# A later outer product, and ScalarE's plain copies of the first expert's values

**Profiler page.** One profiled execution on the slowest core, in us unless ns is written; L12 is line 12 of the kernel. 1 busy time (PEld: TensorE's weight loads), 2 busy tenths in 40 slices (PEclk: granted clock), 3 DMA queues, 4 the chain that ended last, 5 costly groups with the idle time before them and its releaser, 6 DMA issues.

```text
span 291.0 us, 5164 instructions; the slowest of 8 cores (288.7 to 291.0 us)
## 1 busy us (share of the span) xinstructions
PE 262.2 (90%) x1933; PEld 201.5 (69%) x1933; DVE 211.5 (73%) x522; ACT 126.3 (43%) x360; POOL 56.4 (19%) x55
## 2 busy tenths in 40 slices
PE   8888799998799999999994998999859989999996
PEld 6566586547665557989573777886646788867795
DVE  2658977938377547967889678677996776796773
ACT  2155265832369983021791440327814304277100
POOL 4313006991100000120013222100133121000000
PEclk9899999999799999999996899999968999999999
DMA  6995000000007511000570200006602000065200
GB/s 157 320 329 205 0 2 0 3 0 2 0 0 164 132 34 42 2 0 2 124 171 3 72 0 2 0 0 160 136 3 74 0 0 2 23 160 133 72 2 18
DMA packets 7561, 18.57 MB, mean 64 GB/s; under 512 B 1072, under 2 KB 4592, under 8 KB 7280
## 3 DMA queue, kind: packets, MB, share of 16 engines
q1 hardware_dynamic: 7536, 18.24, 23.3%
HBM read 17.81 MB, written 0.43 MB: 63 GB/s over the span
## 4 chain that ended last, share of the span: by engine, by line
PE 58%; DVE 26%; issue 6%; ACT 5%; POOL 3%; POOLq 0%; ACTq 0%; DVEq 0%
PE bank L1170 15%; PE bank L191 5%; PE bank L1117 5%; DVE all_states L476 4%; PE bank L1119 4%; PE bank L1118 4%; PE bank L809 3%; DVE mixer_vaug L1284 3%; PE bank L1143 3%; PE bank L793 2%; DVE all_turned_place L1330 2%; PE bank L973 2%; PE bank L1156 2%; PE bank L616 2%; DVE mixer_probs L1322 1%
## 5 line engine op out<-in xcount | busy, mean ns | idle before, releaser
L1284 DVE COPY_PREDICATED mixer_vaug<-moe_onehot,bank 128x512 f32<-128x512 uint32 x64 | 45.4, 730 | 18.3 <-PE bank L1119 18.2
L1170 PE MATMUL bank<-all_pack_moe_o,all_turned_place 128*128 128x128 f32 x352 | 44.7, 278 | 1.4 <-DVE all_turned_place L1330 0.9
L1170 PEld LDWEIGHTS bank<-all_pack_moe_o,all_turned_place 128*128 128x128 f32 x352 | 41.5, 192 | 3.4 <-DVE all_turned_place L1330 1.7
L191 PE MATMUL bank<-all_clock_rows 128*128 128x256 bf16 x275 | 38.6, 289 | 1.1 <-POOL all_clock_rows L239 1.1
L1330 DVE TENSOR_TENSOR all_turned_place<-moe_masks,mixer_probs 128x512 f32<-128x512 bf16 x44 | 31.5, 739 | 8.7 <-PE bank L1170 8.3
L1117 PE MATMUL bank<-all_experts_high,moe_n_high 128*128 128x512 f32 x64 | 31.0, 484 | 3.0 <-DVE mixer_vaug L1284 2.9
L191 PEld LDWEIGHTS bank<-all_clock_rows 128*128 128x128 bf16 x275 | 26.9, 103 | 9.6 <-issue 2.9
L1215 ACT ACTIVATE mixer_probs<-mixer_probs,moe_minus_max 128x128 f32<-128x128 f32 x64 | 28.3, 443 | 5.1 <-DVE moe_minus_max L1296 5.0
L1224 ACT ACTIVATE all_turned_place<-bank,moe_top_gate 128x256 f32<-128x256 f32 x64 | 23.4, 417 | 14.5 <-PE bank L1143 14.1
L476 DVE TENSOR_TENSOR_SCAN all_states<-all_decay,all_states 128x256 f32<-128x256 f32 x32 | 26.0, 855 | 0.5
L174 POOL TENSOR_TENSOR all_rstd<-all_var_eps,all_minus_half 128x2 f32<-128x2 f32 x12 | 9.5, 789 | 85.3 <-DVE all_var_eps L169 85.2
(11 more groups left out here) (212 smaller groups left out, 444.6 us busy)
## 6 DMA issues: line engine op xcount, KB each, us to landing
moe_masks<-masks_out SPq DMA_DIRECT2D x32, 256.0 KB, 6.1
all_pack_moe_v<-in_moe_v SPq DMA_DIRECT2D x1, 2048.0 KB, 16.9
all_pack_moe_o<-in_moe_o SPq DMA_DIRECT2D x1, 2048.0 KB, 21.7
moe_coefs<-coefs_out SPq DMA_DIRECT2D x16, 128.0 KB, 3.1
all_pack_mix_back<-in_mix_back SPq DMA_DIRECT2D x1, 640.0 KB, 9.4
all_pack_moe_front<-in_moe_front SPq DMA_DIRECT2D x1, 608.0 KB, 11.0
all_pack_mix_front<-in_mix_front SPq DMA_DIRECT2D x1, 581.5 KB, 7.6
all_pack_gla<-in_gla SPq DMA_DIRECT2D x1, 520.5 KB, 22.3
```

The lines of the kernel that those rows point to most:

```text
L191: pe.matmul(k.bank[bank][:, T:2 * T], k.clock_rows[:, 0:P], k.clock_rows[:], start=fresh, stop=True, skip_group_check=True)
L1170: ins = pe.matmul(acc[:, t * C:(t + 1) * C], s.picked[g % 3][:, j, t * P:(t + 1) * P], w["moe_o"][:, p, e + j, :], start=(g == 0 and j == ...
L1284: dve.copy_predicated(s.values[:, t, :, :], s.onehot[:, t, :, e:e + 1].bitcast(U32).broadcast_to([P, EH, EK]), e_banks[j % 2][:, :].rearra ...
```

**Old kernel.**

| what | value |
|---|---|
| median time of 3 runs | 292.92 us (292.51 to 292.93) |
| time of the profiled execution | 292.8 us |
| its span, slowest of 8 cores | 291.0 us (others from 288.7) |
| granted TensorE clock of the cores, mean | 0.965 to 0.982 |
| TensorE busy | 262.2 us (90%) |
| VectorE busy | 211.5 us (73%) |
| ScalarE busy | 126.3 us (43%) |
| GpSimd busy | 56.4 us (19%) |
| predicated copies (L1284), 128x512 | 64, 45.4 us, mean 730 ns |
| scans of 128x256 (L476) | 32, 26.0 us, mean 855 ns |

**Task.**

```python
# MoE block: each head of each token picks one expert of 8
gates = sigmoid(x @ w_gate); sel = argmax(gates); gm = one_hot(sel) * gates
values = einsum('bhne,ehdk,bnd->bhnk', gm, value_experts, x)
attn = softmax(causal(q * SCALE @ k^T))
out = einsum('bhij,bhjk->bhik', attn, values)
out = einsum('bhne,ehkd,bhnk->bhnd', gm, output_experts, out)

# GLA block: a recurrence along the tokens, per head, D = 8
S = exp(gk_t)[..., None] * S + k_t[..., None] * v_t[..., None, :]
o_t = einsum('bhdv,bhd->bhv', S, q_t) * SCALE
...
x = x + 0.5 * L1_ffn(x); x = x + L1_attn(x); x = x + 0.5 * L1_ffn(x)
```

**Change tried.** In runs 1 and 2, chunk 1 of the GLA recurrence moves by some places: TensorE spreads its values behind step 8 (it was 7) and those of chunk 2 behind step 9 (it was 8); VectorE does its outer product and scans behind step 9, where the factors have been divided, instead of step 8, ahead of the division. TensorE's transpose of the factors, and ScalarE's copy of it, stand one step later in runs 1 and 2; VectorE's division stays behind pair 8. In runs 1, 2 and 3 ScalarE copies the whole bank of expert 0 for both token tiles into `values`, ahead of its exponentials; VectorE's predicated copies of those two pairs are gone, and its first other copy waits for both.

```diff
-GLA_AT = {"tensor": (2.5, 4, 4.5, 6.5, 7, 8, 10, 11, 13, 16, 17, 22, 23), "scalar": (2, 3, 4, 4, 4, 5, 17, 17, 20, 20, 27),
-          "pool": (0, 4, 12, 12, 17, 17, 21), "vector": (0, 0.5, 4.5, 7, 8, 10, 12, 20, 22, 25)}
+GLA_AT = {"tensor": (2.5, 4, 4.5, 6.5, 8, 9, 10, 11, 13, 16, 17, 22, 23), "scalar": (2, 3, 4, 4, 4, 5, 17, 17, 20, 20, 27),
+          "pool": (0, 4, 12, 12, 17, 17, 21), "vector": (0, 0.5, 4.5, 7, 9, 10, 12, 20, 22, 25)}
...
-COEFS_AT = (2, 1, 1, 1)
+COEFS_AT = (2, 2, 2, 1)
...
     act.activation(s.masksT[:], s_banks[2][0:EH * NE, 0:T], ACT.Copy).then_inc(s.masksT_ready, 1)
+    if r:
+        for j in range(TILES):
+            act.wait_ge(s.experts_ready, of(r, j + 1, SEL))
+            act.activation(s.values[:, j, :, :].rearrange("p h e -> p (h e)"), k.bank[E_BANKS[j % 2]][:, :],
+                           ACT.Copy).then_inc(s.selected, 1)
...
         dve.wait_ge(s.experts_ready, of(r, j + 1, SEL))
-        if j >= TILES:
+        if r and j < 2 * TILES:
+            dve.wait_ge(s.selected, of(r, TILES, SEL))
+        elif j >= TILES:
             dve.wait_ge(s.selected, of(r, j - TILES + 1, SEL))
...
         for h in (2 * p, 2 * p + 1):
-            select(h)
+            if r == 0 or h >= TILES:
+                select(h)
             beside.until(AT_HEAD + h)
     for h in range(EH):
         select(EH + h)
-        if h == COEFS_AT[r] - 1:
+        if h == COEFS_AT[r] - (1, 2, 2, 1)[r]:
```

**Forecast.** The prediction took the middle of runs 1 and 2 to be bound by VectorE's order, the head mostly by TensorE. It summed 292.9 - 5.0 (order) + 0.4 (copies) = 288.3 us, range 286.2 to 291.3.

**Outcome.** Run time went down by 0.79%.

The changed kernel takes 290.47 us (median of 4 runs, 290.37 to 290.53) against 292.85 us before: 2.4 us less, ratio 0.9921 with a 95% interval of 0.9903 to 0.9938. The profiled execution took 290.53 us, with a span of 288.7 us on the slowest core (core 1).

What follows compares the result with a forecast made beforehand.

Steps and rivals of the forecast that it cites:

- the likeliest case: Whole kernel: 288.3 us, from 292.9 - 5.0 + 0.4, with chance 0.88 of being faster by over 0.2%.
- the term of 5.0 us: Runs 1 and 2: the new order of VectorE's work gains 2.5 us a run, 5.0 us for two.
- the sum: Whole kernel: 292.9 - 5.0 for the order + 0.4 for the copies = 288.3 us.
- The multiply that ends the factors: Middle of runs 1 and 2, VectorE: falls from 1.68 us to about 0.2 us, as GpSimd's product hasn't started.
- TensorE's wait of 3.37 us at the transpose of the factors: Middle of runs 1 and 2: goes, as the factors are ready about 3.4 us earlier.
- the 1.5 us stall: Middle of runs 1 and 2: VectorE gets back its stall of 1.5 us; chunk 1's 1.9 us are only moved.
- 2.5 us a run: Runs 1 and 2: VectorE's stall of 1.5 us plus about 1 us of later waits for pairs.
- the way to lose: GLA runs: GpSimd's product stalls chunk 2's outer product and scans, late copies hold the front; 294 us.
- The further 1 us: Later in the part, runs 1 and 2: TensorE is ahead, so VectorE no longer waits for pairs; about 1 us.
- ScalarE's copies cost 0.4 us: Runs' heads: VectorE loses six copies, 4.4 us busy, ScalarE gains six of about 0.6 us; +0.4 us in all.
- The later copy of the transposed norm: Runs 1 and 2: the GLA's copy, at 140.88, gets later and may hold TensorE for some tenths.

Runs made afterwards that it cites:

- the changed kernel with the short product: Changed kernel, with GpSimd's first GLA product computing one of its four blocks and TensorE summing that block four times; 286.40 us, ratio 0.9773.
- the kernel before with TensorE's wait cut to 1.88 us: Kernel before, with GpSimd's first GLA product computing one of its four blocks and TensorE summing that block four times; 289.63 us against 293.0, ratio 0.9878.

**Why the prediction was right in direction and too large in size.**

The main cause of the 2.4 us is the order: VectorE now divides the factors before chunk 1's outer product and scans. With that alone the kernel took 290.62 us (ratio 0.9922), against 290.47 us for the whole change (0.9921) and 292.85 us before. The time lay inside the stated range of 286.2 to 291.3 us, but the likeliest case, 288.3 us, promised a gain of 4.6 us, and about half of it came. The mechanism behind the term of 5.0 us held only in its first half, so it is the width of the range, and not the sum, that took the result in.

In the middle one of the eight cores runs 1 and 2 together became 1.5 us shorter. Two things make that up. VectorE lost a stall of 1.49 us a run and took on a new one of 1.09 us, and with the clock held up in both kernels the two runs differ by 1.07 us. The lower clock that follows TensorE's wait cost 0.4 us less than before. The slowest core, which sets the metric, gained 2.4 us, as in run 2 the lower clock cost the two cores that start late, one of them the slowest before, less than the others (the run took 55.5 and 55.6 us there, 56.7 to 57.0 on the others but one). Why it did stays open.

- The multiply that ends the factors stalls behind GpSimd's product, and will take 0.2 us once it comes first: right. It fell from 1.68 us to 0.18 us. The cause was shown from the other side as well: in the kernel before, with the product cut to a quarter (which leaves out part of the computation) and the order untouched, it took 0.18 us too.
- TensorE's wait of 3.37 us at the transpose of the factors goes: right, after the change there is none.
- VectorE gets back the 1.5 us stall and about 1 us more, 2.5 us a run: this is the step that failed. The stall wasn't removed but handed on. GpSimd's 2.37 us product starts when chunk 1's scans end, wherever they stand, and it now meets the scans of chunk 2, whose pair took 2.36 us for 1.27 us, 1.09 us more in each of two runs. So the stalls gave 0.40 us in run 1 and not 1.5. The prediction had named this collision as the way to lose and gave it no share in the likeliest case. It had expected chunk 2's outer product to stall too; that kept its 0.68 us beside the product. With the product cut to a quarter in the changed kernel the pair was 1.27 us again, and the kernel took 286.4 us.
- The further 1 us was to come from TensorE being ahead, so that VectorE wouldn't wait for it. The reverse happened: TensorE waited 2.29 us for VectorE, behind those scans, and then ran for some microseconds at the lower clock, as it had done behind the 3.37 us wait before. The prediction had no term for the clock. It cost 3.86 us in runs 1 and 2 together before and 3.45 us after, measured by keeping TensorE busy with matmuls of zeros in the wait: 289.37 us for the kernel before, 287.91 us for the changed one. With the clock held in both, runs 1 and 2 together differ by 1.07 us, (55.02 + 55.12) - (54.61 + 54.46). The waits of VectorE that the further 1 us was to win back, 0.30 and 0.77 us on core 0 of the kernel before, came from that clock too: with TensorE kept busy in the kernel before, VectorE no longer waits there, the order of chunk 1 untouched. And where the product was cut to a quarter and the clock stayed up, run 1 took 53.5 us with either order.
- ScalarE's copies cost 0.4 us: the size was small, as forecast, and the sign was off. With them alone the kernel took 292.73 us against 292.92, ratio 0.9984 (0.9969 to 0.9998). VectorE lost six copies of 0.73 us, but the head of a run is bound by TensorE (busy 10.44 us of 10.50 in that of run 1 on core 0 of the kernel before), and run 3, which got only them, is as long as before (26.88 us between its blocks, 26.89 before). The later copy of the transposed norm held TensorE for 0.34 us, as the prediction had feared, and the products of the next expert, which before had waited for VectorE's copy, started 0.3 us earlier within the run (139.70 in a run that began at 136.17, against 140.62 and 136.80).

What the two stalls have in common is told by a page as well. The Trainium skill, "SBUF — State Buffer", section "Who interferes with whom", says that a VectorE instruction with two SBUF inputs contends with a GpSimd instruction that reads SBUF. It calls the pair of ports that they share an exclusive lock, and says that the order of issue decides who blocks. The traces agree: the small multiply and the scans, both with two SBUF inputs, ended only after the product had, which had started first, while the predicated copies out of PSUM kept their 0.70 to 0.75 us beside it.

**What to carry to other kernels.**

When an instruction that stalls behind another engine's long one is moved out of the way, ask which instruction takes its place. Here the long product followed the work that released it, and landed on the next instruction that it could block. Ask of a wait of TensorE two things: whether its length costs anything, which it doesn't where VectorE sets the pace, and what the stretch at the lower clock behind it costs. Matmuls of zeros in the wait measured the second part by itself: 3.45 us for two runs of the changed kernel.

**What the runs showed of the hardware.**

A multiply of 128x16 elements took 1.67 us beside GpSimd's product and 0.18 us without it. It began 0.7 us into the product and ended with it.

In the changed kernel a wait of 2.3 us of TensorE was followed by the lower clock on seven cores of eight, in both GLA runs. The one core that kept its clock through both had waited as long (2.29 and 2.34 us), and its span was 283.9 us, where the others had 287.8 to 288.7. In the changed kernel with the short product the wait was 1.2 to 1.3 us and the clock fell only on one core, in one of the two runs. In the kernel before with TensorE's wait cut to 1.88 us the clock fell on six cores of eight in run 1 (on core 0: 0.89 and 0.71 in the stretches from 153 to 162 us) and on all eight in run 2. So the same wait was followed by either level, and what decides between them wasn't settled. The Trainium skill, "TensorE: Matmul & The Clock Gate", section "What's actually happening", puts it so: "the default state is throttled, and activity releases the throttle". The stretches at 1.00 in the two kernels whose waits were filled with matmuls agree with that.
